# A six-stage kernel with its setup, first norms, loop tails, carried batches and counting products rearranged

## The chip, the cores and the metric

The kernel runs on one core of a Trainium2 chip. The metric is the time of one execution on the device in microseconds (us), here as the median of three runs. One further execution was profiled; all rows below come from it.

The engines that matter are PE (matrix products; its weight loads are shown as PEld), DVE (VectorE), ACT (ScalarE), POOL (GpSimd) and SP, which only issues DMAs here. Each runs its own list of instructions in order, and they meet by semaphores.

## The reference, cut to what matters

`x` is 32 batches of 256 rows by 128 columns, f32. Six residual blocks follow one another, each on a layer norm without learned weights (`ln`):

```python
x = x + 0.5 * ffn(ln(x))     # binarized w1, w2 (alpha*sign), exact gelu, hidden 512
x = x + gau(ln(x))           # its own second layer norm; groups of 32 rows: relu^2 attention, plus linear attention; silu gate
x = x + 0.5 * ffn(ln(x))
x = x + 0.5 * moe(ln(x))     # 8 experts, top 2, capacity 76, position in an expert = running count (cumsum)
x = x + lin(ln(x))           # linear attention, 16 heads of 64
x = x + 0.5 * moe(ln(x))
```

A layer norm needs, for each row, mean and 1/sqrt(var + 1e-5). The position of a token in its expert's buffer is the number of tokens before it, all first choices counted ahead of the second choices.

## The kernel before

All of `x` stays in SBUF as 64 tiles of 128 rows (two a batch) and 10 spare, zeroed tiles: five spare batches on which the software pipelines may run past the end. `k.stats` holds `bn_stats` of every tile (count, mean and variance of even and of odd columns), and whoever updates a tile computes the tile's new statistics at once, so a stage's norm needs only arithmetic on columns: `[128, tiles]` arrays with one column a tile.

The stages are `setup`, `ffn0`, `gau1`, `ffn2`, `moe3`, `lin4`, `moe5`. Each is one block: every engine has its own program, written out by hand in the order in which it runs, and no engine passes a block's end before all have reached it. Nothing reorders instructions; what waits in an engine's list holds all that stands behind it.

- **setup** (L99 on). SP issues the three weight DMAs (L127 to L129), the first two of four pieces of `x` (L131, 16 tiles and 1 MB each), `b1`, `b2`, `off_block`, `rel` and 29 resident weights (L137). ACT issues pieces 2 and 3 first (L150), then waits for the weights and takes their signs. DVE binarizes the weights, then computes `bn_stats` of all 64 tiles, piece by piece as they land (L191), and `b2_half` (L195).
- **Norm.** `vector` (L232) works on all 74 columns in a chain of dependent DVE instructions, with a square root on ACT in its middle (`scalar`, L274); ffn0, ffn2 and gau1 begin with it (gau1 twice over, for its two norms). `columns(lo, hi)` (L252) does the same for some columns by DVE alone, with an integer first guess and three Newton steps: 17 instructions. moe3, lin4 and moe5 use it. `apply` (L280) normalises one tile.
- **ffn** (ffn0 and ffn2). For a batch DVE normalises two tiles, PE transposes them (L431), ACT and DVE split the result in three bf16 parts (L473, L382, L477, L386), PE multiplies by the signs of `w1` (`up`, 12 products, L440), ACT does the gelu (L484), PE multiplies by `w2` (`down`, 16 products, L450), DVE adds the result and the bias to `x` and takes statistics (L390, L395, L292). The prologue handles batches 0 to 3 in part; then 32 turns, two to an iteration (L407). In turn b PE does `up(b+1)`, `transpose(b+3)`, `down(b)`, and DVE does `normalise(b+4)`, `split_rest(b+3)`, `add_out(b)`, `low_part(b+3)`, `add_bias(b)`. The last turns run ahead into the spare batches.
- **gau1.** In turn b PE does `project_qk(b+1)`, `keys_values(b)`, `project_v(b+1)`, `mix(b)`, `transpose_lin_k(b+1)`, `project_gate(b+1)`, `similarity(b+1)`, `transpose_z(b+2)`, `project_out(b)`. Before its loop DVE prepares two residual scales from the norm (L778, L779), z of batch 0 (L280), then `split_heads` (L806), `bias_v` (L812), `attention` (L825), z of batch 1.
- **moe3 and moe5.** Routing is spread over running slots between the expert products. `count(b)` (L1577 on) is seven small PE products into one bank: for each of two tiles the triangular matrix times the tile's mask (16 columns: 2 choices by 8 experts), for the second tile all ones times the first tile's mask, and all ones times each tile's first choices (8 columns). Of the 64 counted batches 60 lie in running slots. The last four batches of moe3 are carried: their results are gathered after it, in lin4.
- **lin4.** DVE adds the four carried batches to `x` (`combine`: four additions L1455, two statistics L292), then computes the norm's columns 56 to 73, then enters its loop of 31 turns (L1247), which begins with `normalise` of batch b+2 and `divide` of the heads. PE's `apply_heads` (L984), transposes (L1000) and K (L934) of turn 0 need these.

## Time and profile before

| | us |
|---|---|
| median of the runs (2459.01, 2459.9, 2463.73) | 2459.9 |
| the profiled execution | 2451.6 |
| its span, first to last instruction | 2449.7 |
| PE busy | 2261.4 |
| DVE busy | 1594.4 |
| ACT busy | 1306.4 |
| POOL busy | 720.0 |

The span is cut at the block ends: setup to 31.5, ffn0 to 154.5, gau1 to about 389, ffn2 to about 512, moe3 to 1063, lin4 to 1890, moe5 to the end. Times in rows count from the span's start. A row of the timeline gives the start, the duration, the engine, the line and the operation, its output and inputs, how many instructions it groups, and in brackets how long the engine had been idle and what released it.

### The profile page before, as it was taken

To read this page: it belongs to the slowest core of one execution; us is meant where nothing else is said; L and a number is where in the kernel's file an instruction comes from. 1 tells how busy PE (TensorE), PEld (TensorE's weight loads), DVE (VectorE), ACT (ScalarE), POOL (GpSimd) and SP (SyncE) were. 2 spreads that over 40 slices of the span, in tenths; PEclk is the share of its full clock that TensorE was granted. 3 is DMA by queue.
4 is the path that set the end of the run, shared out by engine and by line. 5 is a ranking of instruction groups with operands and counts; after the bars stand their busy time and mean duration, and the time that the engine had idled before them with its cause. 6 is when DMAs were issued, how large, how long until landed. Compare 5 with 4: busy or idle time off the path is not lost.

```text
span 2449.7 us, 48056 instructions
## 1 busy us (share of the span) xinstructions
PE 2261.4 (92%) x14882; PEld 1811.5 (74%) x14882; DVE 1594.4 (65%) x5061; ACT 1306.4 (53%) x2705; POOL 720.0 (29%) x814
## 2 busy tenths in 40 slices
PE   3979998968999999969999999999997889999996
PEld 3969997967766767757778787777776776667676
DVE  5877776776667766566565656565656666676754
ACT  3755555744444444446666666666663444444443
POOL 1202220024547665430000000000000356565654
PEclk9989999989999999999999999999998999999998
DMA  7040000000011111110000000000000001111122
GB/s 256 0 163 0 0 0 0 0 2 18 24 32 42 33 40 37 48 34 0 0 0 0 0 0 0 0 0 0 0 0 0 12 23 36 43 47 48 42 55 73
DMA packets 71011, 67.98 MB, mean 28 GB/s; under 512 B 9712, under 2 KB 58352, under 8 KB 70512
## 3 DMA queue, kind: packets, MB, share of 16 engines
q1 hardware_dynamic: 61648, 47.68, 6.2%
q0 software_dynamic: 8192, 16.79, 3.1%
q10 hardware_dynamic: 1056, 2.10, 0.3%
q8 instruction: 56, 0.92, 0.2%
q14 instruction: 59, 0.48, 0.1%
HBM read 32.47 MB, written 34.08 MB: 27 GB/s over the span
## 4 chain that ended last, share of the span: by engine, by line
PE 49%; DVE 3%; issue 2%; ACT 1%; POOL 0%; DMA 0%; ACTq 0%; POOLq 0%; DVEq 0%
PE moe_bank L1628 6%; PE moe_bank L1614 5%; PE lin_bank L1008 5%; PE moe_bank L1618 5%; PE lin_bank L934 5%; PE lin_bank L942 4%; PE lin_bank L953 4%; PE lin_bank L961 4%; PE lin_bank L984 4%; PE lin_bank L1000 2%; PE moe_bank L1602 2%; PE lin_bank L971 1%; ACT lin_xT L1071 0%; DVE all_x L1455 0%; POOL all_landed L1446 0%
## 5 line engine op out<-in xcount | busy, mean ns | idle before, releaser
L1692 ACT ACTIVATE moe_fc<-moe_bank,all_b_fc 128x380 f32<-128x380 f32 (+2 forms) x512 | 262.8, 513 | 312.6 <-PE moe_bank L1614 299.0
L1804 DVE SCALAR_TENSOR_TENSOR moe_act<-moe_bank,all_b_moe_gate,moe_fc 128x380 f32<-128x380 f32 (+2 forms) x512 | 270.4, 531 | 203.5 <-PE moe_bank L1618 113.3
L1618 PE MATMUL moe_bank<-moe_rowsT,all_w_gate 128*128 128x380 f32 (+2 forms) x1024 | 348.7, 422 | 6.9 <-DVE moe_act L1804 6.9
L1614 PE MATMUL moe_bank<-moe_rowsT,all_w_fc 128*128 128x380 f32 (+2 forms) x1024 | 353.9, 427 | 0.0
L1628 PEld LDWEIGHTS moe_bank<-all_w_proj,moe_act 128*128 128x128 f32 x2688 | 316.7, 193 | 12.4 <-ACT moe_act L1699 1.8
L1628 PE MATMUL moe_bank<-all_w_proj,moe_act 128*128 128x128 f32 x2688 | 324.5, 277 | 1.4 <-ACT moe_act L1699 1.4
L1446 POOL DMA_INDIRECT all_landed<-rows_out,all_take_at x256 | 266.5, 1041 | 128.7 <-issue 126.9
L1618 PEld LDWEIGHTS moe_bank<-moe_rowsT,all_w_gate 128*128 128x128 f32 x1024 | 185.9, 190 | 94.9 <-DVE moe_act L1804 9.6
L1524 POOL TENSOR_SCALAR moe_hot<-all_slot_ids,moe_slot 128x608 bf16<-128x608 f32 x120 | 219.3, 1835 | 85.8 <-issue 51.5
L1171 POOL COPY lin_xn_ones<-lin_xn 128x254 f32<-128x254 f32 x32 | 12.8, 400 | 741.0 <-PE lin_bank L942 737.6
L1699 ACT ACTIVATE moe_act<-moe_act 128x760 f32<-128x760 f32 (+2 forms) x256 | 181.5, 709 | 91.1 <-DVE moe_act L1804 91.0
L1075 ACT ACTIVATE lin_neg<-lin_bank 128x512 f32<-128x512 f32 x256 | 151.7, 593 | 101.7 <-PE lin_bank L934 57.3
L984 PEld LDWEIGHTS lin_bank<-lin_kv,lin_qT 128*128 128x128 f32 x1024 | 144.8, 191 | 70.4 <-issue 54.2
L1614 PEld LDWEIGHTS moe_bank<-moe_rowsT,all_w_fc 128*128 128x128 f32 x1024 | 165.8, 191 | 26.6
L1079 ACT ACTIVATE lin_neg<-lin_neg 128x512 f32<-128x512 f32 x256 | 161.0, 630 | 8.0
L1103 ACT ACTIVATE lin_gate_tanh<-lin_bank,all_bg_half 128x256 f32<-128x256 f32 x256 | 103.6, 469 | 108.1 <-PE lin_bank L961 108.0
L984 PE MATMUL lin_bank<-lin_kv,lin_qT 128*128 128x130 f32 x1024 | 152.6, 276 | 7.5 <-DVE lin_heads L1215 7.1
L1514 POOL CAST moe_parts<-moe_xn 128x256 bf16<-128x256 f32 x64 | 28.1, 439 | 437.7 <-DVE moe_xn L280 365.9
L1602 PE MATMUL moe_bank<-moe_hot,moe_parts 128*128 128x304 bf16 x768 | 120.7, 294 | 29.1 <-issue 23.7
L1813 DVE TENSOR_TENSOR moe_expert_out<-moe_bank,all_b_proj 128x384 f32<-128x384 f32 (+1 forms) x128 | 64.8, 506 | 127.1 <-PE moe_bank L1628 118.2
L934 PE MATMUL lin_bank<-all_wk,lin_xT 128*128 128x512 f32 x256 | 131.0, 616 | 5.0 <-ACT lin_xT L1071 5.0
L1602 PEld LDWEIGHTS moe_bank<-moe_hot,moe_parts 128*128 128x128 bf16 x768 | 71.7, 98 | 81.6 <-issue 59.9
(219 smaller groups left out, 4410.8 us busy)
## 6 DMA issues: line engine op xcount, KB each, us to landing
rows_out<-moe_expert_out SPq DMA_DIRECT2D x80, 128.0 KB
rows_out<-all_zeros SPq DMA_DIRECT2D x1, 9728.0 KB, 28.0
rows_out<-moe_expert_out SPq DMA_DIRECT2D x80, 62.0 KB
all_landed<-rows_out,all_take_at POOLq DMA_INDIRECT x256, 2.7
out<-all_x SPq DMA_DIRECT2D x5, 640.0 KB
rows_out<-moe_expert_out SPq DMA_DIRECT2D x48, 64.0 KB
all_w_fc<-in_w_fc SPq DMA_DIRECT2D x1, 2048.0 KB, 9.6
all_w_gate<-in_w_gate SPq DMA_DIRECT2D x1, 2048.0 KB, 13.6
```

Source lines behind the costliest of these rows:

```text
L934: nc.tensor.matmul(bank[j][:, :], xT[:, j // 2 * P:(j // 2 + 1) * P], k.wk[:, j % 2 * HU:(j % 2 + 1) * HU], start=True, stop=True).then_in ...
L984: last = nc.tensor.matmul(bank[4 + n % 2][:, i * 2 * DH1:(i + 1) * 2 * DH1], qT[:, p, t * P:(t + 1) * P], kv[:, p, :], start=True, stop=True)
L1079: nc.scalar.activation(neg[:, j, :], neg[:, j, :], ACT.Exp, scale=-1.0).then_inc(exps.sem, 1)
L1446: nc.gpsimd.indirect_dma_start(landed[:, b % LANDED, t, h, :], None, k.rows_out, bass.IndirectOffsetOnAxis(take_at[:, i, h:h + 1], 0), bou ...
L1524: nc.gpsimd.tensor_scalar(hot[:, b % 2, t, :], k.slot_ids[:, :], slot[:, b % 2, t, 0:1], None, ALU.is_equal).then_inc(hot_first, 1)
L1602: last = nc.tensor.matmul(bank[sent_bank(b, h)][:, 0:HALF], parts[:, b % PARTS, q, t, :], hot[:, b % 2, t, h * HALF:(h + 1) * HALF], start ...
L1614: nc.tensor.matmul(bank[FC + j % 2][:, 0:c.width], k.w_fc[:, e, j * P:(j + 1) * P], rowsT[:, c.n % 2, e, 0:c.width], start=True, stop=True ...
L1618: nc.tensor.matmul(bank[GATE + j % 2][:, 0:c.width], k.w_gate[:, e, j * P:(j + 1) * P], rowsT[:, c.n % 2, e, 0:c.width], start=True, stop= ...
L1628: last = nc.tensor.matmul(bank[OUT][:, j * DIM:(j + 1) * DIM], act_in[:, i % 2, h, j * P:(j + 1) * P], k.w_proj[:, e * MC + h, :], start=( ...
L1692: nc.scalar.activation(fc[:, j, 0:c.width], bank[FC + j % 2][:, 0:c.width], ACT.Identity, bias=k.b_fc[:, e * MC + j:e * MC + j + 1]).then_ ...
L1699: nc.scalar.activation(a, a, ACT.Silu).then_inc(act_sb, 1)
L1804: nc.vector.scalar_tensor_tensor(act_in[:, i % 2, j, 0:c.width], bank[GATE + j % 2][:, 0:c.width], k.b_moe_gate[:, e * MC + j:e * MC + j + ...
```

## The change

It has five parts. **Setup in pieces:** ACT waits for the weights before it issues its two pieces of `x`; setup takes statistics of the first 16 tiles only. The other 48 and the 10 spare tiles get theirs in ffn0: 16 in the prologue, three in each of turns 0 to 11, six after turn 11. **Norms of first columns apart:** `vector` and `scalar` are gone. ffn0, ffn2 and gau1 begin with `columns(0, 8)`. ffn2 does the other 66 columns before its loop; ffn0 does 24 before its loop and 42 between turns 11 and 12, where its loop is cut in two; gau1, whose `columns` does both norms at once in 18 instructions, does the other 66 between z of batch 0 and `split_heads`. **Last turns without work ahead:** the last four turns of each ffn and the last two of gau1 are written out, without the work for spare batches. **Carried batches one per attention turn:** turns 0 to 3 of lin4 are written out, a combine after each; columns 56 to 73 follow the fourth. **Four counting products:** `count` multiplies both tiles' masks by the triangle at once (32 columns), adds the first tile's counts to the second tile, and adds the first choices by two products whose input is read twice over.

```diff
             def _(act):
+                act.wait_ge(w_in, 48)
                 for i in range(2, 4):
                     act.dma_start(k.x[...], xv[...]).then_inc(k.x_in[i], 16)
-                act.wait_ge(w_in, 48)
...
-                for i in range(4):
-                    dve.wait_ge(x_in[i], 16)
-                    for t in range(16 * i, 16 * i + 16):
-                        last = nc.vector.bn_stats(k.stats[:, t, :], k.x[:, t, :])
+                dve.wait_ge(k.x_in[0], 16)
+                for t in range(X_PART):
+                    last = nc.vector.bn_stats(k.stats[:, t, :], k.x[:, t, :])
...
 # ffn, DVE
-                norm.vector(dve)
+                norm.columns(dve, 0, FIRST)          # FIRST = 8
...
+                known = X_TILES
+                if first:
+                    dve.wait_ge(k.x_in[1], 16)
+                    known = 2 * X_PART
                 for b in range(3):
                     normalise(0, b, b % 2)
+                    if first:
+                        raw = raw_stats(X_PART + 6 * b, 6 if b < 2 else 4)
                     split_rest(0, b, b % 2)
                     low_part(0, b, b % 2)
+                if first:
+                    raw.then_inc(late, 1)
+                    dve.wait_ge(late, 1)
                 normalise(0, 3, 1)
-                with dve.Fori(0, BATCHES, 2) as b:
+                norm.columns(dve, FIRST, known)
+                begun = 0
+                if first:
+                    begun = 12
+                    for i in (2, 3):
+                        dve.wait_ge(k.x_in[i], 16)
+                    with dve.Fori(0, begun, 2) as b:
+                        for s in range(2):
+                            turn(b + s, s)
+                            raw_stats((b + s) * 3 + known, 3)
+                    raw_stats(known + 3 * begun, X_TILES - known - 3 * begun).then_inc(late, 1)
+                    dve.wait_ge(late, 2)
+                    norm.columns(dve, known, X_TILES)
+                with dve.Fori(begun, BATCHES - 4, 2) as b:
                     for s in range(2):
+                        turn(b + s, s)
+                for b in range(BATCHES - 4, BATCHES):
+                    turn(b, b % 2, BATCHES - 1 - b)
...
 # gau, DVE
-                norm.vector(dve)
+                norm.columns(dve, 0, FIRST)
...
                 normalise(0, 0)
+                residual_scales(0, FIRST, 2)
+                norm.columns(dve, FIRST, X_TILES)
                 split_heads(0, 0, 0)
                 bias_v(0, 0)
                 attention(0, 0)
                 normalise(0, 1)
+                residual_scales(FIRST, X_TILES, 4)
...
 # lin, DVE
-                for b in k.carried.batches:
-                    k.carried.combine(dve, b, late)
-                norm.columns(dve, k.carried.batches[0] * TILES, X_TILES)
-                with dve.Fori(0, BATCHES - 1) as b:
+                for b, carried in enumerate(k.carried.batches):
+                    turn(b)
+                    k.carried.combine(dve, carried, late)
+                norm.columns(dve, k.carried.batches[0] * TILES, X_TILES)
+                with dve.Fori(len(k.carried.batches), BATCHES - 1) as b:
+                    turn(b)
...
 # moe, PE
-                        nc.tensor.matmul(ps, k.tri[:, :], mask[:, b % 2, t, :, :]..., start=True, stop=False)
-                        if t:
-                            nc.tensor.matmul(ps, k.ones[:, :], mask[:, b % 2, t - 1, :, :]..., start=False, stop=False)
-                        for s in range(TILES):
-                            last = nc.tensor.matmul(second, k.ones[:, :], mask[:, b % 2, s, 0, :], ...)
+                    nc.tensor.matmul(ps, k.tri[:, :], m.rearrange("p t k e -> p (t k e)"), start=True, stop=False)
+                    nc.tensor.matmul(ps[:, TKE:], k.ones[:, :], m[:, 0, :, :]..., start=False, stop=False)
+                    second = ps.rearrange("p (t n) -> p t n", t=TILES)[:, :, EXPERTS:]
+                    for t in range(TILES):
+                        last = nc.tensor.matmul(second, k.ones[:, :], m[:, t:t + 1, 0, :].broadcast_to([P, TILES, EXPERTS]), ...)
```

The end of the ffn0 prologue on DVE, before (`ffn_xn` is the normalised tile, `ffn_x_rest` and `ffn_x_parts` the split; L407 enters the loop):

```order
L280 TENSOR_SCALAR ffn_xn<-all_x,ffn_mean,ffn_rstd 128x128 x2
L382 TENSOR_TENSOR ffn_x_rest<-ffn_bank,ffn_x_parts 128x256
L386 TENSOR_TENSOR ffn_x_parts<-ffn_x_rest,ffn_x_parts 128x256
L280 TENSOR_SCALAR ffn_xn<-all_x,ffn_mean,ffn_rstd 128x128 x2
L407 UNCONDITIONAL_BRANCH
L407 ISA
```

The same place after (L371 is `raw_stats`; L228 on is `columns`, which goes on for 15 more rows of 24 columns):

```order
L247 TENSOR_SCALAR ffn_xn<-all_x,ffn_mean,ffn_rstd 128x128 x2
L371 BN_STATS all_stats<-all_x 128x6 x4
L349 TENSOR_TENSOR ffn_x_rest<-ffn_bank,ffn_x_parts 128x256
L353 TENSOR_TENSOR ffn_x_parts<-ffn_x_rest,ffn_x_parts 128x256
L247 TENSOR_SCALAR ffn_xn<-all_x,ffn_mean,ffn_rstd 128x128 x2
L228 TENSOR_TENSOR ffn_mean<-all_stats 128x24
L229 TENSOR_SCALAR ffn_mean<-ffn_mean 128x24
```

Statistics now stand between the normalisation and the split, and a norm of 24 columns between the last normalisation and the loop.

The end of a pair of ffn0 turns on DVE, before (the loop ends after turn 31, L417 prepares a constant):

```order
L292 BN_STATS all_stats<-all_x 128x6
L407 REGISTER_ALU
L407 COMPARE_AND_BRANCH
L417 CAST all_tri<-all_tri_in 128x128
L418 MEMSET all_ones 128x128
```

After, the first loop ends behind turn 11, with three L371 in every turn of it:

```order
L371 BN_STATS all_stats<-all_x 128x6
L404 REGISTER_ALU
L404 COMPARE_AND_BRANCH
L371 BN_STATS all_stats<-all_x 128x6 x6
L228 TENSOR_TENSOR ffn_mean<-all_stats 128x42
L229 TENSOR_SCALAR ffn_mean<-ffn_mean 128x42
```

A break of six statistics and a norm of 42 columns now stands in the middle of the stage.

In lin4 on DVE, before (`lin_qT` is the last query feature of the prologue; the combine and its statistics stand there four times in all):

```order
L1202 SCALAR_TENSOR_TENSOR lin_qT<-lin_bank,lin_neg 128x512 x4
L1455 SCALAR_TENSOR_TENSOR all_x<-all_landed,all_prob,all_x 128x128 x4
L292 BN_STATS all_stats<-all_x 128x6 x2
L1455 SCALAR_TENSOR_TENSOR all_x<-all_landed,all_prob,all_x 128x128 x4
L292 BN_STATS all_stats<-all_x 128x6 x2
```

After, at the end of turn 2 (L1273 and L259 are `update`; L247 is `normalise`, L1253 the first `divide` of turn 3):

```order
L1273 TENSOR_TENSOR all_x<-lin_bank,all_x 128x256
L259 BN_STATS all_stats<-all_x 128x6 x2
L1502 SCALAR_TENSOR_TENSOR all_x<-all_landed,all_prob,all_x 128x128 x4
L259 BN_STATS all_stats<-all_x 128x6 x2
L247 TENSOR_SCALAR lin_xn<-all_x,lin_mean,lin_rstd 128x128 x2
L1253 TENSOR_SCALAR lin_den<-lin_bank 128x4
```

One combine stands between two turns where four stood ahead of the loop.

## Rows read from the trace of the kernel before

**Rows 1.** The page's first section: busy time, share and instructions of each engine.

```profile
PE 2261.4 (92%) x14882; PEld 1811.5 (74%) x14882; DVE 1594.4 (65%) x5061; ACT 1306.4 (53%) x2705; POOL 720.0 (29%) x814
```

**Rows 2.** Busy time by stretch: PE, PEld, DVE, ACT, POOL, clock; here ffn0.

```profile
31.50:154.50 123.00, 110.74 (x978) 104.32 (x978) 94.81 (x285) 90.00 (x205) 27.53 (x71) 1.00 0.14 56
```

**Rows 3.** Timeline of setup: start, duration, engine, line, operation, count, idle before.

```profile
8.73 6.68 SPq L132 DMA_DIRECT2D all_b<-in_b  x1
...
19.69 9.38 DVE L191 BATCH_NORM_STATS2 all_stats<-all_x 128x6 f32<-128x128 f32 x48 [1.10 <-DMA all_x<-in_x]
...
30.20 0.89 SPq L137 DMA_DIRECT2D all_tri_in<-in_tri  x1
31.72 0.29 DVE L235 TENSOR_TENSOR ffn_mean<-all_stats 128x74 f32<-128x74 f32 x1 [2.52 <-remote]
```

**Rows 4.** Timeline of ffn0: prologue, then two turns of the loop.

```profile
35.76 0.60 DVE L280 TENSOR_SCALAR ffn_xn<-all_x,ffn_mean,ffn_rstd 128x128 f32<-128x128 f32 x2
37.55 0.42 DVE L382 TENSOR_TENSOR ffn_x_rest<-ffn_bank,ffn_x_parts 128x256 f32<-128x256 f32 x1 [1.19 <-ACT ffn_x_parts L473]
...
53.87 1.95 PE L450 MATMUL ffn_bank<-all_w2T,ffn_hT 128*128 128x128 f32 x16
54.85 0.60 DVE L280 TENSOR_SCALAR ffn_xn<-all_x,ffn_mean,ffn_rstd 128x128 f32 x2 [0.35 <-issue]
...
57.18 1.95 PE L450 MATMUL ffn_bank<-all_w2T,ffn_hT 128*128 128x128 f32 x16
57.28 0.53 DVE L292 BATCH_NORM_STATS2 all_stats<-all_x  x2
57.87 0.60 DVE L280 TENSOR_SCALAR ffn_xn<-all_x,ffn_mean,ffn_rstd 128x128 f32 x2
```

**Rows 5.** Timeline of DVE: columns of 4 (moe3), of 52 and 18 (lin4).

```profile
512.83 0.17 DVE L256 TENSOR_TENSOR moe_mean<-all_stats 128x4 f32<-128x4 f32 x1 [0.53 <-DVE all_stats L292]
...
515.94 1.20 DVE L280 TENSOR_SCALAR moe_xn<-all_x,moe_mean,moe_rstd 128x128 f32<-128x128 f32 x4
...
1069.19 0.24 DVE L256 TENSOR_TENSOR lin_mean<-all_stats 128x52 f32<-128x52 f32 x1
...
1072.94 0.21 DVE L267 SCALAR_TENSOR_TENSOR lin_rstd<-lin_norm_tmp,lin_rstd 128x52 f32<-128x52 f32 x1
...
1099.38 0.60 DVE L280 TENSOR_SCALAR lin_xn<-all_x,lin_mean,lin_rstd 128x128 f32 x2 [0.56 <-DVE lin_rstd L267]
```

**Rows 6.** Timeline of ffn0's last turn, PE.

```profile
148.64 1.47 PE L440 MATMUL ffn_bank<-ffn_x_parts,all_w_signT 128*128 128x256 bf16 x12
...
150.17 1.95 PE L450 MATMUL ffn_bank<-all_w2T,ffn_hT 128*128 128x128 f32 x16
```

**Rows 7.** Timeline of gau1's start.

```profile
155.47 0.29 DVE L235 TENSOR_TENSOR gau_mean<-all_stats 128x74 f32<-128x74 f32 x1 [0.99 <-DVE all_bg_half L419]
...
163.24 0.60 DVE L280 TENSOR_SCALAR gau_z<-all_x,gau_mean,gau_rstd 128x128 f32<-128x128 f32 x2
...
172.39 0.69 PE L603 MATMUL gau_bank<-gau_nT,all_w_qk 128*128 128x256 f32 x2 [0.73 <-ACT gau_nT L734]
```

**Rows 8.** Timeline of gau1's last turn, PE.

```profile
385.36 1.03 PE L615 MATMUL gau_bank<-gau_nT,all_w_h 128*128 128x256 f32 x4
```

**Rows 9.** Timeline of PE around one counting group in moe3.

```profile
704.32 0.17 PE L1584 MATMUL moe_bank<-moe_mask,all_tri 128*128 128x16 bf16 x1
...
704.50 0.89 PE L1614 MATMUL moe_bank<-moe_rowsT,all_w_fc 128*128 128x380 f32 x2
705.22 0.80 PE L1618 MATMUL moe_bank<-moe_rowsT,all_w_gate 128*128 128x380 f32 x2
```

**Rows 10.** Timeline of lin4's first turn: one combine, DVE and PE.

```profile
1090.00 1.26 DVE L1455 SCALAR_TENSOR_TENSOR all_x<-all_landed,all_prob,all_x 128x128 f32<-128x128 f32 x4
...
1100.88 1.23 PE L984 MATMUL lin_bank<-lin_kv,lin_qT 128*128 128x130 f32 x4 [6.35 <-DVE lin_heads L1215]
```

**Rows 11.** Busy time and granted clock by stretch, around that PE stall.

```profile
1098.00:1103.00 5.00, 2.12 (x9) 2.12 (x10) 3.94 (x17) 0.00 (x0) 0.00 (x0) 0.50 0.02 5
```

More of the change, by code:

```diff
@@ L45 @@
 ROOT_GUESS = 1597463007.0
+FIRST = 8
+X_PART = 16
 LANDED = 4
@@ L112, in setup_stage @@
         bank = k.banks(2)
-        x_in = [k.sem(f"x_in{i}") for i in range(4)]
+        k.x_in = [k.dma_sem(f"x_in{i}") for i in range(4)]
         xv = d["x"].rearrange("b (t p) d -> p (b t) d", p=P)
@@ L400, in add_bias, with raw_stats, turn @@
                     last.then_inc(stat.sem, 1)
+                def raw_stats(lo, n):
+                    for t in range(n):
+                        last = nc.vector.bn_stats(k.stats[:, lo + t, :], k.x[:, lo + t, :])
+                    return last
+                def turn(b, s, more=4):
+                    if more >= 4:
+                        normalise(b, 4, s)
+                    if more >= 3:
+                        split_rest(b, 3, 1 - s)
+                    add_out(b)
+                    if more >= 3:
+                        low_part(b, 3, 1 - s)
+                    add_bias(b)
@@ L457, in _ @@
                 transpose(0, 2, 0)
-                with pe.Fori(0, BATCHES, 2) as b:
+                with pe.Fori(0, BATCHES - 4, 2) as b:
                     for s in range(2):
-                        up(b + s, 1, (s + 1) % 2)
+                        up(b + s, 1, 1 - s)
                         transpose(b + s, 3, 1 - s)
                         down(b + s, s)
+                for b in range(BATCHES - 4, BATCHES):
+                    if b + 1 < BATCHES:
+                        up(b, 1, 1 - b % 2)
+                    if b + 3 < BATCHES:
+                        transpose(b, 3, 1 - b % 2)
+                    down(b, b % 2)
             @block.scalar
@@ L839, in update, with turn @@
                     last.then_inc(stat.sem, 1)
+                def turn(b, s, more=2):
+                    if more >= 2:
+                        normalise(b, 2)
+                    residual(b)
+                    if more:
+                        split_heads(b, 1, 1 - s)
+                        bias_v(b, 1)
+                    gate_result(b, s)
+                    if more:
+                        attention(b, 1)
+                    update(b)
                 normalise(0, 0)
+                residual_scales(0, FIRST, 2)
+                norm.columns(dve, FIRST, X_TILES)
                 split_heads(0, 0, 0)
@@ L845, in _ @@
                 normalise(0, 1)
[L846 removed]
+                residual_scales(FIRST, X_TILES, 4)
+                with dve.Fori(0, BATCHES - 2, 2) as b:
                     for s in range(2):
[L848 to L854 removed]
+                        turn(b + s, s)
+                for b in (BATCHES - 2, BATCHES - 1):
+                    turn(b, b % 2, BATCHES - 1 - b)
                 dve.wait_ge(stat.sem, stat.at(BATCHES - 1))
```

167 lines of the change are left out of this document (72 added, 95 removed).

## The prediction, made before the changed kernel ran

> **What bounds the kernel now.** I read the page's busy times first, then busy time by stretch, then the timeline at each place that the change touches. PE is busy 92% of the span [rows 1], so a microsecond counts only where PE waits, or where PE loses work. In ffn0, PE is busy 110.74 of 123.00 us and DVE 94.81 [rows 2]: DVE has less room there than the page's 65% suggests, and the loop tells how much less. PE's `down` comes every 57.18 − 53.87 = 3.31 us. A DVE turn without any wait takes 57.87 − 54.85 = 3.02, and one turn in two begins after 0.35 in which DVE waited for nothing that the trace shows (the loop's end), so a turn costs DVE 3.02 + 0.17 = 3.19 of 3.31 [rows 4]. That is the row to keep in mind: 0.12 us a turn are free. At stage ends and starts every engine waits for one chain, and its length counts in full.
>
> **Setup.** DVE's first ffn0 instruction starts at 31.72 and was released from outside. SP's last issue ends at 30.20 + 0.89 = 31.09, DVE's statistics at 19.69 + 9.38 = 29.07 [rows 3]. So SP's list of issues ends the stage. It is held until 8.73 by the second `x` piece's issue and then for 6.68, to 15.41, by the next one; the 33 issues behind take 31.09 − 15.41 = 15.68, or 0.475 each. After, ACT's two pieces start only when the weights are there, so weights and piece 0 no longer share with them from the start. No row shows that, so I bound it by these two holds. At best each halves: 4.4 + 3.3 = 7.7 (gain 7.7). At worst the first goes to 5.7 and the second stays: 12.4 (gain 3.0). I take 4.4 + 5.7 = 10.1, gain **5.3**: piece 0 is issued ahead of ACT's pieces, but meets them later. DVE's list loses 48 statistics and would end near 18, though the signs come later on ACT, behind its issues. The Trainium skill ("DMA: Bandwidth & Descriptors", "Queues, rings and completion order") has each DMA engine take turns between the queues that have work for it. By it piece 0 shares with ACT's two pieces as soon as they are issued, whatever was issued first; that speaks for the worst end (3.0 instead of 5.3, the sum −0.8). The row's 6.68, with all three under way, agrees with sharing, and leaves open how much of piece 0 has landed by then.
>
> **First norms.** `vector` takes 35.76 − 31.72 = 4.04 [rows 3, 4]; a `columns` of few columns 515.94 − 512.83 = 3.11 [rows 5]. The chain is almost the same price for 4 columns or 8. ffn0 and ffn2 start **0.9** earlier each.
>
> **Statistics in ffn0.** A statistic in a row costs 9.38 / 48 = 0.195 [rows 3]; in the loop, with its addresses computed, 0.53 for two [rows 4], about 0.25 apart. Three pieces:
> - Prologue: six take 1.2 and fit the 1.19 that DVE waits ahead of the split [rows 4]. `columns` of 24 stands bare: between 3.11 for 4 and 1072.94 + 0.21 − 1069.19 = 3.96 for 52 I take 3.4, and 0.56 to enter the loop [rows 5]. DVE's loop starts 15.0 after the first normalisation (35.76), where now it starts about 11.0 after.
> - Turns 0 to 11: 3.19 + 3 × 0.25 = 3.94 at worst, 3.78 with 0.195; I take 3.85. Against 3.31 that is 12 × 0.54 = 6.5.
> - Break: six statistics 1.25, 42 columns 3.8, loop entry 0.56: 5.6.
>
> Now turn 2 begins at 54.85 [rows 4], so turn 12 at 54.85 + 10 × 3.31 = 87.95, 52.2 after 35.76 (turn 0 waits some 1.5 for PE). After: 15.0 + 46.2 + 5.6 = 66.8. That is 14.6 later, less 0.9 that DVE is ahead of PE now: **+13.7** (11 to 15.5). Nothing gives it back: in turns 12 to 27 DVE's 3.19 meets PE's 3.31.
>
> **ffn2.** 66 columns stand bare before the loop: 4.2 + 0.56, of which PE's queued `up` and `transpose` hide about half: **+2.4** (1 to 4).
>
> **Tails.** In the last ffn turn `up` for a spare batch starts at 148.64 and `down` at 150.17 [rows 6]: 1.5 less, of which `down` may wait 0.1 to 0.2 for `add_out` of the turn before: **−1.4** for each ffn. gau1's last turn loses the gate's product (1.03, [rows 8]) and those of q, k and v beside the copies that `mix` waits for: **−1.45** (0.8 to 2.5).
>
> **gau1's start.** z of batch 0 comes 163.24 − 155.47 = 7.77 after the stage's start; after, about 3.35, one instruction more than 3.11. But the 66 columns for both norms, 18 steps of some 0.29, take 5.15 and stand ahead of `split_heads`, the PE chain's next supplier. So `split_heads` gains only 2.0, and as PE's products of v and gate are then done, `project_qk(1)` (172.39 [rows 7], 16.9 after the start) moves to 13.6: **−3.3** (1.5 to 4.4).
>
> **Counts.** Seven products start within 704.50 − 704.32 = 0.18, 0.026 each [rows 9]. Three fewer, in 60 slots where PE is the bound: 60 × 3 × 0.026 = 4.7; I take **−4.2**, since the first product becomes wider (32 columns for 16). Not more than 6.9: the two products behind a group take 0.89, the next two of the same shape 0.80 [rows 9], so a group lays another 0.09 bare, and 3/7 of 0.27 is 0.115. Not less than 1.6, if each doubled input costs double (0.026 saved a group). The trace has no product of 32 columns. The Trainium skill ("TensorE: Matmul & The Clock Gate", "Wait — 56ns, not 53.3ns?") gives a floor of about 25 ns from start to start, met at 32 columns; by it, an estimate, the wider product is free and the term −4.5.
>
> **lin4.** Before, four combines (1.26 and two statistics, some 1.8 each, [rows 10]) and the columns make PE wait 6.35 in turn 0, and PE comes back at the lower clock level, granted 0.50 (1.2 of 2.4 GHz) until 1103 [rows 11]: 2.1 us at half speed, 1.1 lost at least: 7.5 to 8. After, a combine between turns delays `normalise` and the `divide`s behind it; PE has queued work over some of it. Between 0 and 1.8 I take 1.0 three times. The fourth combine and 18 columns, 1.8 + 3.2, stand together and cost about 4.5. Sum 7.5 against 7.8: **−0.3** (−1.5 to +2.5).
>
> **Sum.** −5.3 − 0.9 + 13.7 − 1.4 − 3.3 − 1.45 − 0.9 + 2.4 − 1.4 − 4.2 − 0.3 = **−3.05**. Against the profiled execution that is 2451.6 − 3.05 = 2448.5. The median lies 8.3 above that execution, and I carry the difference: 2459.9 − 3.0 = **2456.9**. A measurement of this kernel can tell about 0.2%, 4.9 us, from no change.
>
> **Rivals.**
> - *Faster: more is saved than I count.* Counts at 6.9 (−2.7), a statistic at 0.195 in the loop (−0.9), setup at 7.7 (−2.4), gau1 at 4.4 (−1.1): 2449.8; two or three of them already pass the 0.2%. For it: each is inside its bound. Against: they are four separate things. Chance 0.28.
> - *Slower: statistics in the loop cost more than 0.25.* Each has addresses of its own to compute, which DVE's list shows as separate instructions. At 0.45 a turn lasts 3.19 + 1.35 = 4.54, 12 × 0.69 = 8.3 more: 2465.2. It decides from 0.44 on (a turn of 4.5). Against it: the pair of 0.53. Chance 0.10.
> - *Setup doesn't shorten*, because piece 0 lands as late as now: +5.3, 2462.2. For it: SP's hold of 6.68 may be a matter of ring space and not of rate. Chance 0.08.
> - *The clock.* PE idles some 4.5 in ffn0's break and again after lin4's fourth combine. A stall of 6.35 came with a granted clock of 0.50 [rows 10, 11]; if these two do the same, each costs at least the 1.1 seen there, and I take 1.7: 2460.3. The Trainium skill ("TensorE: Matmul & The Clock Gate", "HAM oscillation") says that idle gaps re-throttle PE; whether 4.5 is enough, no row decides. Chance 0.14.
>
> My forecast has 0.40. The range runs from just under the faster rival to the slower: 2448 to 2465. Within 0.2% lie most of the forecast (0.34), the clock and most of the setup case; faster has its rival and the forecast's lower edge (0.06), slower its rival and 0.02: faster 0.34, same 0.54, slower 0.12.
>
> **What would show it.** DVE's first ffn0 instruction near 26.4; a period of `down` near 3.85 until turn 11, and 3.31 from turn 12; a PE stall of about 4 at the break; `down` of turn 31 ending some 6 later than now; `project_qk(1)` 13.6 after gau1's start; lin4 as long as now; each MoE stage 2 shorter. Wrong would be: a period of 3.31 in the first turns (statistics free), or one above 4.5.

## The result, and the profile after

Both kernels were timed in turn on one chip, 14 runs each. The changed kernel takes **2465.8 us** in the median (2462.0 to 2468.4), the kernel before 2460.0 (2458.6 to 2463.7): a ratio of **1.0021**, 95% interval 1.0014 to 1.0028. That is 5.8 us slower, just past the 0.2% bound and 0.8 above the range's upper end. The prediction said 2456.9 and no difference that can be told.

The page's busy times after, in the order of [rows 1] (engine, busy us, share of the span, instructions):

```profile
PE 2264.9 (92%) x14634; PEld 1804.3 (73%) x14634; DVE 1601.3 (65%) x5111; ACT 1288.3 (52%) x2670; POOL 717.3 (29%) x812
```

PE has 248 instructions fewer and is not less busy; nothing here says where the time went. Stage lengths do. A stage is counted here from DVE's first norm instruction to that of the next stage (setup from 0). The means are over the profiled executions, of all kernels of this study, in which that stage is written as before or as changed (gau1 without the two kernels that only move its code):

| stage | before (profiles) | after (profiles) | difference | forecast |
|---|---|---|---|---|
| setup | 32.0 (3) | 29.8 (8) | −2.3 | −5.3 |
| ffn0 | 124.5 (4) | 137.5 (8) | +13.0 | +11.4 |
| gau1 | 236.2 (4) | 235.0 (5) | −1.3 | −4.75 |
| ffn2 | 123.1 (4) | 122.6 (9) | −0.5 | +0.1 |
| moe3 and moe5 | 1122.7 (4) | 1121.2 (9) | −1.5 | −4.2 |
| lin4 | 818.5 (4) | 817.7 (8) | −0.8 | −0.3 |
| sum | | | +6.6 | −3.05 |

Each of the long stages varies by 2 to 4 us from one execution to the next, so the table's lower rows are good to a microsecond or two. The first profile of before was a short execution: 2451.6, where the 14 timed runs take 2458.6 to 2463.7.

**Setup.** Timeline after (SPq and ACTq are the issuing lists of SP and ACT), against [rows 3]:

```profile
2.38 4.39 SPq L133 DMA_DIRECT2D all_x<-in_x  x2
6.82 5.47 SPq L134 DMA_DIRECT2D all_b<-in_b  x1
...
19.57 1.06 SPq L139 DMA_DIRECT2D all_wk<-in_wk  x1
...
28.33 1.30 SPq L139 DMA_DIRECT2D all_tri_in<-in_tri  x1
```

```profile
5.18 0.86 ACTq L153 DMA_DIRECT2D all_x<-in_x  x1
...
14.79 3.18 DVE L192 BATCH_NORM_STATS2 all_stats<-all_x 128x6 f32<-128x128 f32 x16
...
30.26 0.17 DVE L228 TENSOR_TENSOR ffn_mean<-all_stats 128x8 f32<-128x8 f32 x1 [9.38 <-remote]
```

SP's second hold ends at 6.82 + 5.47 = 12.29, where I took 10.1 and bounded it by 12.4. Then single issues are held again: that of `wk` takes 1.06 and that of `tri` 1.30 where most take 0.43. DVE's statistics are done at 17.97; after one more short instruction it waits 9.38 for the stage's end, which is SP's list. (The list behind the hold has 31 issues, not the 33 that the prediction counted.)

**ffn0.** DVE after, with the one POOL row that matters; against [rows 4]:

```profile
33.45 0.60 DVE L247 TENSOR_SCALAR ffn_xn<-all_x,ffn_mean,ffn_rstd 128x128 f32<-128x128 f32 x2
...
48.33 0.62 DVE L247 TENSOR_SCALAR ffn_xn<-all_x,ffn_mean,ffn_rstd 128x128 f32 x2 [0.47 <-DVE ffn_rstd L241]
...
51.20 0.76 DVE L371 BATCH_NORM_STATS2 all_stats<-all_x  x3
52.01 0.61 DVE L247 TENSOR_SCALAR ffn_xn<-all_x,ffn_mean,ffn_rstd 128x128 f32 x2
...
78.24 2.35 POOL L285 TENSOR_TENSOR all_wv_less_last_row<-all_wv,ffn_wv_last_row 128x1024 f32<-128x1024 f32 x1
78.62 2.30 DVE L247 TENSOR_SCALAR ffn_xn<-all_x,ffn_mean,ffn_rstd 128x128 f32 x2 [0.32 <-issue]
...
91.43 0.60 DVE L247 TENSOR_SCALAR ffn_xn<-all_x,ffn_mean,ffn_rstd 128x128 f32 x2
...
94.23 1.91 DVE L371 BATCH_NORM_STATS2 all_stats<-all_x  x9
...
100.43 0.34 DVE L247 TENSOR_SCALAR ffn_xn<-all_x,ffn_mean,ffn_rstd 128x128 f32 x1 [0.47 <-DVE ffn_rstd L241]
```

Turn 0 starts 48.33 − 33.45 = 14.9 after the first normalisation and turn 12 67.0 after it (forecast 15.0 and 66.8). Between them ten turns take 91.43 − 52.01 = 39.42, but one of them has a normalisation of 2.30 instead of 0.60: it ends 0.33 after POOL's 2.35 us product. Without these 1.7 a turn takes 3.77. PE at the break, and the granted clock by stretch (columns as in [rows 2]):

```profile
101.86 0.66 PE L433 MATMUL ffn_bank<-all_ident,ffn_xn 128*128 128x128 f32 x2 [5.59 <-DVE ffn_x_rest L349]
102.32 3.18 PE L452 MATMUL ffn_bank<-all_w2T,ffn_hT 128*128 128x128 f32 x16
...
106.86 1.95 PE L452 MATMUL ffn_bank<-all_w2T,ffn_hT 128*128 128x128 f32 x16
```

```profile
100.00:103.00 3.00, 1.14 (x5) 1.02 (x6) 2.11 (x6) 1.25 (x4) 0.00 (x0) 0.73 0.01 3
103.00:106.00 3.00, 3.00 (x22) 2.92 (x21) 1.90 (x7) 1.65 (x5) 0.00 (x0) 0.71 0.00 0
```

PE idles 5.59 and comes back at the lower clock (1.2 of 2.4 GHz) for part of the next turn: its `down` takes 3.18 instead of 1.95, and the next one comes 4.54 later instead of 3.31. In seven other kernels with this break it came 4.9 to 6.1 later.

**gau1.** PE after, `project_qk` (L616), first at the start, then in the middle of the loop; against [rows 7]:

```profile
180.17 1.22 PE L616 MATMUL gau_bank<-gau_nT,all_w_qk 128*128 128x256 f32 x2 [0.76 <-ACT gau_nT L755]
...
188.34 0.69 PE L616 MATMUL gau_bank<-gau_nT,all_w_qk 128*128 128x256 f32 x2
...
250.11 0.69 PE L616 MATMUL gau_bank<-gau_nT,all_w_qk 128*128 128x256 f32 x2
...
257.13 0.66 PE L616 MATMUL gau_bank<-gau_nT,all_w_qk 128*128 128x256 f32 x2
...
263.86 0.69 PE L616 MATMUL gau_bank<-gau_nT,all_w_qk 128*128 128x256 f32 x2
```

`project_qk(1)` starts 180.17 − 166.85 = 13.3 after the stage's start (forecast 13.6), but its two products take 1.22 instead of 0.69, and that turn takes 8.17. The granted clock is low there (first row, from this kernel). But this is not the change's doing: in two of the four profiles with gau1 as before the same turn takes 8.34 (second row, from act_waits_only); in the first profile, on which the sum was made, it took 6.69 at full clock.

```profile
180.00:185.00 5.00, 4.83 (x17) 4.07 (x18) 2.71 (x8) 1.51 (x5) 0.00 (x0) 0.67 1.03 385
```

```profile
175.00:180.00 5.00, 5.00 (x24) 4.29 (x23) 2.33 (x5) 1.88 (x4) 0.00 (x0) 0.75 1.03 389
```

Then turns alternate between 7.02 and 6.73, where before every turn took 6.73. DVE's loop restart (the gap between the last instruction of a pass through the loop and the first of the next), after and then before, tells the two apart:

```profile
252.11 0.72 DVE L247 TENSOR_SCALAR gau_z<-all_x,gau_mean,gau_rstd 128x128 f32 x2 [0.44 <-issue]
```

```profile
241.54 0.60 DVE L280 TENSOR_SCALAR gau_z<-all_x,gau_mean,gau_rstd 128x128 f32 x2 [0.28 <-issue]
```

DVE waited 0.28 for "nothing" at the restart, and the normalisation took 0.60; now these are 0.44 and 0.72, 0.28 more in all, and everything in that turn is 0.29 later.

**MoE.** One count group of moe3 after, PE's rows and then DVE's of the same stretch; against [rows 9]:

```profile
715.17 0.18 PE L1628 MATMUL moe_bank<-moe_mask,all_tri 128*128 128x32 bf16 x1
...
715.27 0.89 PE L1659 MATMUL moe_bank<-moe_rowsT,all_w_fc 128*128 128x380 f32 x2
...
717.41 0.94 PE L1647 MATMUL moe_bank<-moe_hot,moe_parts 128*128 128x304 bf16 x6 [0.61 <-issue]
```

```profile
716.47 0.84 DVE L1839 SCALAR_TENSOR_TENSOR moe_hot<-all_slot_ids,moe_slot,moe_hot 128x608 bf16<-128x608 f32 x1
```

A group takes 715.27 − 715.17 = 0.10 instead of 0.18, as forecast. But the `hot` product behind it waits 0.61: the one-hot that it reads is written by DVE until 716.47 + 0.84 = 717.31, whatever PE saved. (The trace writes "issue" there.)

**lin4.** PE's first `heads` of the turn that follows the fourth combine and the columns, and of the next; against [rows 10]:

```profile
1202.38 1.06 PE L1027 MATMUL lin_bank<-lin_kv,lin_qT 128*128 128x130 f32 x8
...
1209.93 0.71 PE L1027 MATMUL lin_bank<-lin_kv,lin_qT 128*128 128x130 f32 x4 [4.36 <-DVE lin_heads L1258]
...
1233.54 1.06 PE L1027 MATMUL lin_bank<-lin_kv,lin_qT 128*128 128x130 f32 x8
```

From one turn's first `heads` to the next the turns take 24.64, 25.18, 25.17, 25.17, 31.16 and then 24.70: 7.8 above five steady turns. Before, the first took 32.68, 8.0 above. The granted clock falls behind PE's idle 4.36:

```profile
1210.00:1213.00 3.00, 2.90 (x10) 2.04 (x11) 2.45 (x7) 0.00 (x0) 0.00 (x0) 0.61 0.00 0
1213.00:1216.00 3.00, 3.00 (x16) 2.16 (x15) 1.56 (x5) 1.97 (x4) 0.00 (x0) 0.82 0.00 0
```

By the granted shares that is 3 × 0.39 + 3 × 0.18 = 1.7 us of lost clock, an estimate.

### The profile page after: what moved, and what is told of

It is laid out like the page before. It is cut to its first block, busy times and chain, and to the rows that moved or that the text cites. A ratio compares the mean times of both kernels' runs of the same rounds, so it can differ in the third digit from the quotient of the medians.

```text
span 2460.2 us, 47215 instructions
## 1 busy us (share of the span) xinstructions
PE 2264.9 (92%) x14634; PEld 1804.3 (73%) x14634; DVE 1601.3 (65%) x5111; ACT 1288.3 (52%) x2670; POOL 717.3 (29%) x812
## 4 chain that ended last, share of the span: by engine, by line
PE 49%; issue 3%; DVE 2%; ACT 1%; POOL 0%; DMA 0%; ACTq 0%; POOLq 0%; DVEq 0%
PE moe_bank L1673 6%; PE moe_bank L1659 5%; PE lin_bank L1051 5%; PE moe_bank L1663 5%; PE lin_bank L977 5%; PE lin_bank L985 4%; PE lin_bank L1004 4%; PE lin_bank L996 4%; PE lin_bank L1027 4%; PE lin_bank L1043 2%; PE moe_bank L1647 2%; PE lin_bank L1014 1%; ACT lin_xT L1114 0%; POOL all_landed L1493 0%; PE moe_bank L1614 0%
## 5 line engine op out<-in xcount | busy, mean ns | idle before, releaser
L1673 PEld LDWEIGHTS moe_bank<-all_w_proj,moe_act 128*128 128x128 f32 x2688 | 318.6, 194 | 12.4 <-ACT moe_act L1744 1.8
```

The costliest lines, as they stand in the source:

```text
L1673: last = nc.tensor.matmul(bank[OUT][:, j * DIM:(j + 1) * DIM], act_in[:, i % 2, h, j * P:(j + 1) * P], k.w_proj[:, e * MC + h, :], start=( ...
```

## The experiments

Theory after comparing the two traces: the statistics in ffn0 cost what was forecast and more; the missing gain is in gau1's alternate turns, in setup and in the counts. Each was tried by itself. The ratios are to the kernel before on the same chip. The unchanged kernel went along first, for the base.

> The kernel before, unchanged, run and profiled once more. The profiled execution that the prediction was worked out from took 2451.6 us, 8.3 below the median of its own runs. Theory 'that execution was a lucky one': this profile shows a span some 5 to 8 us longer, and the excess lies where the granted clock is lower, not in any one place that the change touches. Rival 'the profile is representative, and the difference is outside the span': the span is again within 1 us of 2449.7. A stage that the change leaves alone, such as lin4 from its second turn on, should repeat to 0.1 us in either case.

It took 2460.0 beside 2460.2, with a span of 2460.2 in its profile, 10.5 longer than in the first. Every stage is longer, by 0.4 to 2.7, and a sum made against one profile carries this error in every stage that it reads.

**Statistics back in setup.** The later pieces' statistics stand in setup again, and ffn0's loop is whole; all else is as changed.

```diff
-                dve.wait_ge(k.x_in[0], 16)
-                for t in range(X_PART):
-                    last = nc.vector.bn_stats(k.stats[:, t, :], k.x[:, t, :])
+                for i in range(4):
+                    dve.wait_ge(k.x_in[i], 16)
+                    for t in range(X_PART * i, X_PART * (i + 1)):
+                        last = nc.vector.bn_stats(k.stats[:, t, :], k.x[:, t, :])
...   (and ffn0 as ffn2: one columns(8, 74) ahead of one loop)
```

> The changed kernel with all 64 statistics back in setup, piece by piece as they land; ffn0 then does its other 66 columns before its loop as ffn2 does, and has no break. ACT still waits for the weights first. Theory (the statistics in ffn0 cost 12.8 there, and setup is ended by SP's issues, not by DVE): setup stays within 1 us of the 30.3 of the changed kernel, ffn0 shrinks from 136.6 to about 123 to 125, the whole is 10 to 13 us faster than the changed kernel and 5 to 8 faster than before. Rival (with the statistics back DVE ends setup, since its pieces now land later): setup ends near 32 to 33, and only 9 to 11 us come back.

2453.3, ratio 0.9970 (0.9959 to 0.9981): 12.5 less than the changed kernel, and 6.9 less than before. ffn0 takes 124.5 instead of 137.5; setup ends at 29.75 with all 64 statistics in it, no later than without them: DVE is done at 27.50, SP's last issue ends at 29.12. So moving the statistics bought nothing, and cost 12.5.

**A root of its own.** gau1's second root is a slice of a shared tile in the changed kernel. If computing that address made the alternate turns longer, a tile of its own would undo it. (The added copies also move the later code.)

```diff
-        self.rstd2 = self.r[:, self.roots - 1, :]
+        self.rstd2 = k.sb("rstd2", [P, X_TILES]) if twice else self.rstd
...
+        if self.roots == 2:
+            self.link(dve, nc.vector.tensor_copy(self.rstd2[:, c], self.r[:, 1, c]))
```

> The changed kernel, but the second norm of gau1 gets an array of its own: each columns call there ends with one copy of the second root (0.2 us each, two of them), and the loop's normalise reads that copy, so that its second instruction needs one address computation of the kind that the kernel before has. Theory (in gau1's loop every second turn lasts 7.02 instead of 6.73 because the two scalars of normalise lie in arrays whose offsets differ, and DVE computes one more address behind the loop's jump): all turns 6.73 again, gau1 shorter by 14 x 0.29 = 4.1 less 0.4. Rival (the long turns come from where the loop's code lies, or from the order at its start, and not from the addresses): every second turn stays at 7.02, and gau1 is 0.4 longer.

2464.9, ratio 1.0023 (1.0014 to 1.0032), and long turns of 6.96: the address alone does not make them. The normalisation takes 0.60 again, but the restart now waits 0.51.

**Code moved.** Four or ten tiny writes ahead of a wait in setup, where DVE waits anyway, only move the place at which the later code lies.

```diff
+                for i in range(10):        # or 4
+                    nc.vector.memset(filler[:, i:i + 1], 0.0)
                 dve.wait_ge(b_in, 32)
```

> The changed kernel with four memsets of an unused element more in DVE's setup list, where DVE waits 9 us for SP: every later instruction of DVE lies four further on in its program, nothing else changes. Theory (the time that DVE takes to restart a loop, 0.28 to 0.56 in these traces, goes by where the loop's first instructions lie): the 0.44 and 0.12 ahead of and inside gau1's first normalise change, and with them the length of every second turn (7.02). Rival (it is a matter of the instructions themselves): all loops restart as in the changed kernel: 0.32 in ffn0's first loop, 0.43 in its second, 0.44 in gau1, 0.33 in ffn2, and gau1's long turns stay 7.02.

> As the kernel with four memsets more, with ten. Theory: again other restart times in the four loops, and gau1's long turns follow its own loop's: 6.73 where the restart takes no more than 0.3, longer by what it takes more. Rival: unchanged, 0.32, 0.43, 0.44 and 0.33, turns of 7.02.

DVE's restart of gau1's loop in the kernel with four, then in the kernel with ten:

```profile
253.61 0.62 DVE L250 TENSOR_SCALAR gau_z<-all_x,gau_mean,gau_rstd 128x128 f32 x2 [0.54 <-issue]
```

```profile
252.65 0.62 DVE L250 TENSOR_SCALAR gau_z<-all_x,gau_mean,gau_rstd 128x128 f32 x2 [0.31 <-issue]
```

With four the restart waits 0.54 and long turns stay at 7.02; with ten it waits 0.31, long turns take 6.78, and gau1 takes 231.9 instead of 235.0. Nothing but the place of the code differs in gau1; the written buffer belongs to setup alone. These are one profile each (2468.0 and 2464.2 in total), but 12 restarts in each are alike, and where the code was not moved the restart waits 0.44 in all four profiles. That the place changes the restart's price, and with it the turns, is shown; by what rule is not.

**The loop turned.** If the restart hurts because it stands right ahead of the normalisation on which PE's next turn waits, it should cost nothing at another point of the turn. Here the loop's body begins with `update`, ahead of which DVE waits 0.87 for PE (the last turns, written out, follow suit).

```diff
+                front(0, 0)
-                with dve.Fori(0, BATCHES - 2, 2) as b:
+                with dve.Fori(0, BATCHES - 4, 2) as b:
                     for s in range(2):
-                        turn(b + s, s)
+                        update(b + s)
+                        front(b + (s + 1), 1 - s)
...
```

> The changed kernel with gau1's DVE loop turned by one step: the jump back now stands ahead of update, where DVE waits 0.86 us for PE in every turn, and no longer ahead of normalise; the same instructions in the same order otherwise. Theory (the restart of DVE's loop, 0.31 to 0.56 by the place of its code, costs PE time only because normalise comes behind it without any wait): all turns of gau1 last 6.73, gau1 is 14 x 0.29 = 4 us shorter than in the changed kernel, the whole 2461 to 2463. Rival (the long turns have another cause that happened to change with the shift by ten): turns of 7.02 or 6.78 remain.

2460.1, ratio 1.0001 (0.9991 to 1.0010), 5.6 below the changed kernel. The same three products of PE's as above:

```profile
248.66 0.69 PE L616 MATMUL gau_bank<-gau_nT,all_w_qk 128*128 128x256 f32 x2
...
255.34 0.69 PE L616 MATMUL gau_bank<-gau_nT,all_w_qk 128*128 128x256 f32 x2
...
262.10 0.69 PE L616 MATMUL gau_bank<-gau_nT,all_w_qk 128*128 128x256 f32 x2
```

Turns of 6.68 and 6.76, gau1 230.9: 4.0 less than the mean of the changed stage, what 14 turns of 0.29 make. The rest of the 5.6 isn't placed; it is within what the long stages vary by.

**ACT's wait alone**, on the kernel before.

```diff
             def _(act):
+                act.wait_ge(w_in, 48)
                 for i in range(2, 4):
                     act.dma_start(k.x[...], xv[...]).then_inc(x_in[i], 16)
-                act.wait_ge(w_in, 48)
```

> The kernel before with one edit: ACT waits for the weights before it issues its two pieces of x; all 64 statistics stay in setup. Theory (setup is ended by SP's issues, and these are held until about 12.3 whichever way the statistics go): SP's last issue ends near 29.6 as in the changed kernel, ffn0's first DVE instruction starts near 30, 1.5 to 2 before the 31.7 to 32.2 of the kernel before. Rival of the prediction (piece 0 lands at 10 and the list ends at 25.8): 26.4. Second rival (DVE, which now gets its last piece later, ends setup): 32 or later.

A single run took 2457.8. SP's list, its longest issues:

```profile
2.37 3.61 SPq L131 DMA_DIRECT2D all_x<-in_x  x2
6.04 3.53 SPq L132 DMA_DIRECT2D all_b<-in_b  x1
...
15.02 1.30 SPq L137 DMA_DIRECT2D all_os_beta<-in_os_beta  x1
...
27.61 1.33 SPq L137 DMA_DIRECT2D all_tri_in<-in_tri  x1
```

Here the hold ends at 9.57, even ahead of my 10.1, and setup still ends at 29.57: the 31 issues behind it take 28.94 − 9.57 = 19.4 instead of 15.7. What the hold gave up, later issues took back. The other ten profiles with ACT's wait say the same: the hold ends anywhere from 9.13 to 13.76, the issues behind it take 19.1 to 16.2, and setup ends between 28.85 and 30.57. So 2.3 to 2.5 is what this edit gives, at either end of the hold's length.

**The counts**, undone in the changed kernel and done alone in the kernel before (the diff of the change, backwards and forwards).

> The changed kernel with the seven counting products of before. Theory of the prediction (PE is the bound in the 60 running slots): each group costs 0.08 more and the whole is 4.2 us slower than the changed kernel. Rival (in the MoE stages the routing chain through DVE and POOL ends as late as PE in most slots, so PE only waits the 0.08 elsewhere): the MoE stages stay within 1 us of 550.7 and 569.5, and PE's idle time falls by what its busy time gains.

> The kernel before with the four counting products alone. Theory of the prediction: 4.2 us faster than before. Rival (seven_counts showed only about 1 us between seven and four products in the changed kernel, since PE then waits for the routing chain elsewhere): 0.5 to 2 us faster, which five rounds hardly tell from none; PE's busy time in the two MoE stages falls by 2.3 each, and its idle time grows by more than half of that.

Undone: 2466.9, ratio 1.0027 (1.0015 to 1.0038), 1.1 above the changed kernel. Alone: 2457.7, ratio 0.9992 (0.9983 to 1.0001), 2.4 below before. Both medians fall short of 4.2, but neither run decides: the first interval overlaps that of the changed kernel, the second reaches from 4.2 faster to none. To see whether a group's length counts at all, the first product was issued seven times, so that a group has ten:

```diff
+                    for again in range(7):
                         nc.tensor.matmul(ps, k.tri[:, :], m.rearrange(...), start=True, stop=(again < 6))
```

> The changed kernel with six counting products more per batch: the first one is issued seven times (each writes the same result), so a group has ten products instead of four; nothing else differs. Six more at 0.026 each are 0.156 a group, 9.4 us over the 60 groups in running slots. Theory, from the two earlier runs on the counts: PE is not the bound in most of those slots, and a product costs only what the undone count showed, 1.1 to 2.4 us for three; six then cost 2 to 5, some 2468 to 2471, with the hot product's wait shorter by about what the group takes. Rival: the slots are bound by PE and a group costs its full length, and what the undone counts hid was something else that the change gave back; then 9 more, near 2475, and the hot product waits as long as in the changed kernel.

2469.3, ratio 1.0041 (1.0027 to 1.0055): 3.6 above the changed kernel (4.1, each against its own base) for six products, of 9.4 if each slot had paid. The same place in this kernel, PE and then DVE:

```profile
717.14 0.33 PE L1629 MATMUL moe_bank<-moe_mask,all_tri 128*128 128x32 bf16 x7
...
717.39 0.88 PE L1660 MATMUL moe_bank<-moe_rowsT,all_w_fc 128*128 128x380 f32 x2
...
719.37 0.94 PE L1648 MATMUL moe_bank<-moe_hot,moe_parts 128*128 128x304 bf16 x6 [0.45 <-issue]
```

```profile
718.43 0.84 DVE L1840 SCALAR_TENSOR_TENSOR moe_hot<-all_slot_ids,moe_slot,moe_hot 128x608 bf16<-128x608 f32 x1
```

From the group's start to the `hot` product it is 2.23, as it was 2.24 with four products, and again the product comes right behind DVE's one-hot (719.27). Of the 64 groups in the two MoE stages, 34 keep their distance to the next `hot` product with four, seven and ten products; in 28 of these only four products lie between, and the median is 2.16 each time. In the other 30 more work lies between, and the distance follows the group: 4.15, 4.23 and 4.30, or 12.38, 12.45 and 12.53. So some 30 groups pay: 30 × 0.075 = 2.3 for the change (medians 1.1 and 2.4) and 30 × 0.15 = 4.5 for six products (medians 3.6, or 4.1).

**Combine where DVE waits.** In lin4 the combines stand ahead of `update`, where DVE waits for PE, instead of behind it; the 18 columns stand ahead of turn 4's `update`.

```diff
-                    turn(b)
-                    k.carried.combine(dve, carried, late)
-                norm.columns(dve, k.carried.batches[0] * TILES, X_TILES)
+                    turn(b, lambda: k.carried.combine(dve, carried, late))
+                turn(4, lambda: norm.columns(dve, k.carried.batches[0] * TILES, X_TILES))
```

> The changed kernel with lin4's four combines one step earlier, ahead of update in turns 0 to 3, where DVE waits 5.7 us for PE, and the 18 columns ahead of update in turn 4. Theory (what a combine costs in the changed kernel, 0.35 to 0.48 in turns 0 to 3, and the 6.5 of the last one with the columns, comes from its place between two turns): all turns of lin4 last 24.70, lin4 is 8.2 shorter, the whole near 2457 to 2458. Rival (update itself is on the path, so that a combine of 1.8 ahead of it delays the statistics and the next normalise by as much): turns 0 to 4 stay 0.4 or more too long and lin4 gains less than 4.

2456.9, ratio 0.9981 (0.9972 to 0.9990), 8.8 below the changed kernel. PE's first `heads` of turns 3, 4 and 5:

```profile
1181.91 1.06 PE L1027 MATMUL lin_bank<-lin_kv,lin_qT 128*128 128x130 f32 x8
...
1206.61 1.06 PE L1027 MATMUL lin_bank<-lin_kv,lin_qT 128*128 128x130 f32 x8
...
1231.52 1.06 PE L1027 MATMUL lin_bank<-lin_kv,lin_qT 128*128 128x130 f32 x8
```

The turns with a combine take 24.65 to 24.70, and the one with the columns 24.91 (from 1206.61 on): the same work is free but for 0.2, where it cost 7.8.

**All of it.** Statistics in setup, the turned loop, combines in the wait, and the columns of ffn and gau1 dealt out step by step over the waits of the prologue.

```diff
-                norm.columns(dve, FIRST, known)
+                others = norm.steps(dve, FIRST, known)     # the same 17 instructions, one a step
                 for b in range(3):
                     normalise(0, b, b % 2)
+                    for _ in range((4, 4, 9)[b]):
+                        next(others, None)
```

> The changed kernel with everything that the runs so far point to: all statistics back in setup, gau1's DVE loop turned, the combines and their columns in lin4's waits, and the norm of the other 66 columns put in pieces into the waits of the prologues of ffn0, ffn2 (4, 4 and 9 steps behind the three normalisations) and gau1 (9, 4 and 5 steps). By addition to stats_in_setup (2453.3): minus 4 in gau1's loop, minus 8.2 in lin4, minus 2.2 in each ffn, minus 1 to 2 at gau1's start: 2434 to 2437, 23 to 26 faster than before. Rival (the parts share their gains, since PE's clock falls again behind some other wait): 2440 or more.

**2435.8**, ratio 0.9897 (0.9882 to 0.9913): 25 us faster than before and 30 faster than the changed kernel. ffn0 takes 121.4, gau1 231.0, lin4 810.8. The first steps of the other 66 columns, in ffn0's prologue on DVE:

```profile
34.28 0.27 DVE L233 TENSOR_TENSOR ffn_mean<-all_stats 128x66 f32<-128x66 f32 x1
...
35.62 0.42 DVE L366 TENSOR_TENSOR ffn_x_rest<-ffn_bank,ffn_x_parts 128x256 f32<-128x256 f32 x1 [0.48 <-ACT ffn_x_parts L482]
```

DVE still waits 0.48 for ACT behind them: these steps are hidden. Dealing the columns out was expected to give 2.2 in each ffn and 1 to 2 in gau1. It gave 3.1 in ffn0 (121.4 against 124.5 in stats_in_setup), 0.6 in ffn2, and nothing in gau1 (231.0 against 230.9 with the turned loop).

## Why the prediction missed

The forecast for the difference was −3.05 and the medians say +5.8. In the stage table the sum is off by 9.7: 3.5 in gau1, 3.0 in setup, 2.7 in the counts and 1.6 in ffn0, less 1.1 in ffn2 and lin4. By step:

- **gau1, a step that was missing (+3.9).** The start and the tail were sized right: by the means they gave 3.4 and 1.8 (forecast 3.3 and 1.45). The prediction treated the loop between them as untouched, because no instruction of it changed. But the restart of DVE's loop, with the normalisation behind it, grew by 0.28, and DVE had no room for it in that turn: 14 turns of 7.02 for 6.73, and the loop is 3.9 longer. *Shown* by shift_10 and turned_loop. The slow second turn (8.17) is not part of the miss, since two of the four profiles with gau1 as before have it too; but the sum was made on a profile without it, and against that one the stage came out as long as it was, 234.6 for 234.65.
- **Setup, a term mis-sized (+3.0).** "I take 4.4 + 5.7 = 10.1, gain 5.3". The hold ended at 12.29, near my worst end, and the gain was 2.3 in the mean, below even the bound of 3.0. The step that failed is the one behind it: "the 33 issues behind take 15.68, or 0.475 each", as if that price were fixed. (They are 31, so 0.51 each.) With ACT's pieces issued later, the same issues take 16.2 to 19.4, more where the hold is shorter. Why single issues are held stays open.
- **Counts, a term mis-sized (+1.8 to +3.1).** The 0.08 a group is right. "60 slots where PE is the bound" is wrong: in about half of them DVE's one-hot ends after PE is ready, and the saving becomes PE's wait. I had the page's 92% in mind, and not the row in front of the next `hot` product. *Shown* by the distances with four, seven and ten products.
- **Statistics in ffn0, right within the range, by two errors that offset.** 13.7 was forecast. The table gives 13.0 + 0.85 (first norm) + 1.3 (tail) = 15.1, of which some 2.2 is the clock at the break, so 12.9 for the statistics. Putting them back saved 12.5, though 66 columns then stand bare ahead of the loop. A turn costs 3.77, near the lower end of my 3.78 to 3.94, not 3.85: 1.0 less. But DVE's normalisation took 1.7 longer beside POOL's `wv` product. The same meeting costs PE less before, 0.2 in the first profile and 0.6 to 1.1 in the three others: DVE has some room there. With a turn bound by DVE it counts in full.
- **The clock** is the rival that I gave 0.14, and it came at both places that I named. At the break (+1.2 in this profile, 1.6 to 2.7 in seven others) the idle of 5.59 came with a granted clock of 0.73 and 0.71. At lin4's fourth combine the idle of 4.36 came with 0.61 and 0.82, some 1.7 of loss; the second `heads` product behind it, at 1213.36, took 0.97 for 0.61. No run has the stalls without the clock, so its share is read from these rows and not shown apart.
- **lin4, right as a sum, by luck in its parts.** 7.8 against 8.0 (forecast 7.5 against 7.8). Inside it, a combine between turns cost 0.48 and not 1.0, three times; the fourth with the columns cost 6.46 and not 4.5, most of the excess being the clock.
- **ffn tails and ffn2, right.** A tail gave 1.27 (two turns of 3.10 for 3.31, and a last one of 2.47; forecast 1.4). ffn2 as a whole became 0.5 shorter by the means and 0.1 against the first profile (forecast 0.1 longer).

The rival "statistics above 0.45 each" gave nearly this time (2465.2), but its mechanism did not occur: three statistics took 0.76. The miss is a sum of gains that fell short, each for its own reason.

The Trainium skill ("DMA: Bandwidth & Descriptors", "Queues, rings and completion order") has the queues take turns on each DMA engine; in the prediction it spoke for the worst end of SP's hold. The changed kernel's 12.29 lies at that end (12.4), but in ten other profiles with ACT's wait the hold ended between 9.13 and 13.76, so no run here decides it.

## What to carry to other kernels

Cost a saving by the wait behind it: read what the next dependent instruction on the same engine waits for, and whether another engine's result lands there later anyway. Work that fits nowhere on a busy engine should be dealt out into the waits of its own list, instruction by instruction; the same combines and columns cost 7.8 us between turns and 0.2 inside a wait. And an unchanged loop is not an unchanged price: where an engine's turn has no room, put its restart ahead of a wait, and compare its turn length before and after.

## What the runs showed of the hardware that I had not expected

- DVE's restart of one and the same loop, gau1's, waits 0.31 to 0.54 with the code's place alone: 0.44 in the changed kernel, 0.54 and 0.31 with four and ten instructions put ahead. The kernel before, whose loop differs a little, has 0.28.
- Issues of small DMAs by SP, 0.43 each, were held for 0.8 to 1.5 at single points up to 18 us after SP's hold by the large ones had ended. In two profiles of the same kernel setup ended at 31.7 and 32.2.
- DVE's normalisation took 2.30 instead of 0.60 beside a POOL product of 2.35, and ended 0.33 after it. Before, the same pair:

```profile
80.19 2.36 POOL L318 TENSOR_TENSOR all_wv_less_last_row<-all_wv,ffn_wv_last_row 128x1024 f32<-128x1024 f32 x1
```

```profile
81.31 1.58 DVE L280 TENSOR_SCALAR ffn_xn<-all_x,ffn_mean,ffn_rstd 128x128 f32 x2 [0.33 <-issue]
```

  It began 1.1 into POOL's product and ended 0.3 after it. The Trainium skill ("SBUF — State Buffer", "SBUF: two separate sides") describes a pair of ports that DVE and GpSimd share as an exclusive lock: whichever starts first holds it for the whole instruction. For DVE it says so of instructions in some of its modes or with two inputs from SBUF, not of all. Both rows agree with such a lock, and in before_again and four_counts_only it is another DVE instruction, with two inputs (L386), that takes 1.8 instead of 0.4 beside the same product; but a statistic that began inside it took its usual 0.53 in the first profile. No run here shows that the normalisation is of the kind that the page names, or moved the POOL product on purpose.
- Products of 32 columns start 0.02 to 0.03 apart, like those of 16. The Trainium skill ("TensorE: Matmul & The Clock Gate", "Wait — 56ns, not 53.3ns?") gives a floor of about 25 ns there, and ten products in 0.25, seven of them of 32 columns (ten_products), agree.
